# Attention and routed-experts kernel: SP's plane transfers ahead of its loads, an exchange and the gate's columns issued earlier, the experts' first weights spread over iterations 4 to 11

## The chip, the cores and the metric

One core of one Trainium2 chip runs the kernel. The metric is the device time of one execution in microseconds. The kernel before took 621.99 us in the median of three runs (619.0 to 622.39). Five engines work side by side, each on its own queue of instructions and tied to the others by semaphores: PE (TensorE: matrix products), DVE (VectorE), ACT (ScalarE), POOL (GpSimd) and SP (SyncE, which here only issues DMA transfers).

## The reference

The input is 16 sequences of 256 tokens with 256 features. Everything is float32.

```python
# attention, 16 heads of 16
q, k, v = x @ q_w.T + q_b, x @ k_w.T + k_b, x @ v_w.T + v_b     # q and k then rotated by position
probs = softmax(q @ k.T * 16 ** -0.5)
x = layernorm(x + (probs @ v) @ out_w.T + out_b)
# experts: 16 of them, two for each token
p = sigmoid(x @ gate_w.T); p = p / p.sum(-1)
w, idx = top_k(p, 2); w = w / w.sum(-1)
gate, up = split(x @ gate_up_proj[e])                            # for the chosen experts e
y = (silu(gate) * up) @ down_proj[e]
x = layernorm(x + sum over the two of w * y)
```

## The kernel before

**First part: attention, a pipeline over sequences.** A loop of 22 iterations `i` (0 to 21) runs on every engine. Stages of different sequences `b` share an iteration: in iteration `i` PE makes queries and keys of sequence `i` (`fill`, units `qk0` and `qk1`, L1049), the head maxima of sequence `i - 2` (`max_scores`, L1034), the scores of sequence `i - 3` (`scores`, L1022), its values (units `vv0`, `vv1`, L1054) and its weighted sums (`pv`, L1070), and the later stages up to `i - 6`. PE's order in an iteration is fixed by hand: 8 steps of two halves, with one head of `scores`, one of `max_scores` and at most one unit in each half. Both vv units stand in step 0, `qk0` in step 2, `qk1` in step 4. The remaining part of an iteration's work on DVE, ACT and POOL is written after the head (0 to 15) that it follows.

**From products to stacks.** For each sequence and each half `j` (0 queries, 1 keys): DVE multiplies by the cosine (`turn_cos`, L746), ACT copies with the two halves exchanged (`exchange`, L546), POOL multiplies by the sine and adds (`turn`, L434 and L438), ACT casts the sum to a first bf16 plane (`high_plane`, L554), and POOL makes two more planes (`split`, L444 to L448). For `j = 1` of sequences 0 and 1 DVE does `turn` and `split` (`BY_DVE`, L713 to L726). SP then moves the planes into `stacks` (`stack_plane`, L304 to L313, issues at L312): 24 transfers of 64 KB for a sequence, 12 for each `j`. For sequences 0 and 1 ACT issues 6 of the 24 itself (`BY_ACT`, L622). `stacks` has three slots. `max_scores` of sequence `b` runs in iteration `b + 2` and first waits for all 24 transfers of that sequence, which SP issues in iteration `b + 1` (L1030). The running maxima go to `stacks` by a small transfer of ACT (L562), for which `scores` waits.

**SP's queue in an iteration** (L337 to L368) is, in this order:

1. the load of `xT_b` for sequence `i + 1` (L341), which from iteration 3 on waits until `vv1` of sequence `i - 3`, a unit of this same iteration, is filled (L340),
2. from iteration 4 on a wait for the last scores of sequence `i - 4`, a head of the iteration before (L344), which frees the slot of `stacks`, and then the 12 transfers of `j = 0`,
3. from iteration 3 on the load of `xn` (L350), which POOL reads in the next iteration (`residual`, L459),
4. the 12 transfers of `j = 1`,
5. a piece of 512 KB of the experts' first weights `wgu` (L357) where `WGU_AT` names the iteration: four pieces in iteration 0, then one each in 4 to 7,
6. in iterations 5 to 12 a piece of pad rows of 242 KB (L364).

**The gate's columns** are made once, in iterations 1 to 3: PE takes the mean of the gate's weights (L1113, iteration 2, waits for all of the first loads), DVE subtracts (L837, its iteration 1), PE multiplies by the output weights (L1120) and projects the bias (L1124), DVE copies (L841) and adds (L844), PE makes the bias' gate (L1136, L1139) and DVE copies it (L859). In iteration 1 of DVE the subtraction stands behind `split(0, 1)`, both `turn_cos` and `turn(1, 1)`, and `turn(1, 1)` waits for ACT's `exchange(1, 1)`, which ACT issues after head 10. `keep_warm` (L1101) is a row of matmuls without a use for their result.

**Second part.** A short table stage (about 385 to 438 us) sorts tokens by expert, 79 blocks of 128 rows go through the experts (438 to 567 us), and the answers are added and normalised. The weights `wgu` are first read there.

## Time and profile before

| | us |
|---|---|
| median of three runs | 621.99 |
| lowest and highest run | 619.0, 622.39 |
| the profiled execution | 620.43 |
| its span (first to last recorded instruction) | 618.6 |
| iterations 3 to 14 of the attention part, 50.8 to 322.8 us | 272.0 |
| PE busy, of the span | 535.2 (87%) |

All rows below come from the profiled execution. Starts are microseconds from the beginning of its span. A "waited for" row says how long an engine stood idle ahead of an instruction and what ended that. In a timeline, one row merges neighbouring instructions of a kind (x12: twelve), and its duration reaches from the first start to the last end.

### The profile page before, as it was taken

What the parts mean: (1) busy time and instruction counts of PE and PEld (TensorE: products, weight loads), DVE (VectorE), ACT (ScalarE), POOL (GpSimd) and SP (SyncE); (2) the same over time, 40 slices, a digit from 0 to 9 for tenths busy, and PEclk for the clock granted to TensorE, in tenths of its full rate; (3) what the DMA queues carried; (4) which work ended last, traced back from release to release, by engine and by line L of the source; (5) the groups of instructions that cost most, each with busy time, mean ns of one, the idle gap of its engine ahead of it and who ended that gap; (6) DMA issues with size and microseconds to landing.
All of it is one profiled execution on the core that took longest, in us unless ns stands there. A gap on an engine that the chain in (4) does not pass through costs nothing.

```text
span 618.6 us, 13674 instructions
## 1 busy us (share of the span) xinstructions
PE 535.2 (87%) x3803; PEld 399.0 (64%) x3803; DVE 394.8 (64%) x1187; ACT 341.6 (55%) x865; POOL 380.8 (62%) x471
## 2 busy tenths in 40 slices
PE   8288798999999999999999988834799999999792
PEld 7165475676676676667667665523588888887582
DVE  2467475987877887787787985333255555555372
ACT  2214565686687677667668864820355555542053
POOL 7525464587888887787888840653165655656253
PEclk9687898999999999999999997966799999999897
DMA  8731333455654454454354442116355555553893
GB/s 294 194 81 49 90 104 99 115 167 144 178 145 119 135 145 117 128 158 118 100 149 131 109 138 104 54 52 188 103 163 164 163 164 164 164 164 104 317 370 137
DMA packets 97864, 89.42 MB, mean 145 GB/s; under 512 B 8608, under 2 KB 88224, under 8 KB 97408
## 3 DMA queue, kind: packets, MB, share of 16 engines
q1 hardware_dynamic: 88464, 67.62, 37.2%
q0 software_dynamic: 6864, 18.82, 10.2%
q10 hardware_dynamic: 2464, 2.11, 1.2%
q8 instruction: 34, 0.56, 0.4%
q14 instruction: 38, 0.31, 0.2%
HBM read 40.08 MB, written 27.10 MB: 109 GB/s over the span
## 4 chain that ended last, share of the span: by engine, by line
PE 43%; SPq 30%; DMA 9%; issue 7%; POOL 4%; DVE 3%; ACT 1%; ACTq 1%; POOLq 0%; DVEq 0%
SPq L312 27%; PE ps_score L1188 11%; PE ps_unit L1202 6%; PE ps_unit L1054 5%; DMA stacks<-planes 5%; PE ps_max L1034 3%; PE ps_score L1022 3%; PE ps_score L1180 3%; PE ps_score L1215 2%; POOL xs_dram L426 2%; DVE negmax L731 2%; DMA stacks<-mT 2%; PE ps_max L1196 1%; PE ps_unit L1049 1%; SPq L350 1%
## 5 line engine op out<-in xcount | busy, mean ns | idle before, releaser
L731 DVE TENSOR_REDUCE negmax<-ps_max 128x2 f32<-128x512 f32 x256 | 173.3, 685 | 49.9 <-PE ps_max L1034 49.7
L535 ACT ACTIVATE probs<-ps_score 128x512 f32<-128x512 f32 x256 | 148.4, 597 | 46.9 <-PE ps_score L1022 46.2
L509 POOL DMA_INDIRECT ys_dram<-planes,answer_i x79 | 75.7, 959 | 71.3 <-issue 47.5
L1034 PE MATMUL ps_max<-stacks 96*128 96x256 bf16 x512 | 100.4, 278 | 21.7 <-DMA stacks<-planes 17.1
L1022 PE MATMUL ps_score<-stacks 98*128 98x256 bf16 x512 | 100.2, 278 | 4.4 <-DMA stacks<-mT 4.4
L1188 PE MATMUL ps_score<-wgu,V 128*128 x316 | 82.7, 385 | 0.0
L1022 PEld LDWEIGHTS ps_score<-stacks 98*128 98x128 bf16 x512 | 44.7, 99 | 48.5 <-issue 21.4
L426 POOL DMA_INDIRECT xs_dram<-x,slot_i x64 | 63.8, 996 | 16.8 <-issue 15.5
L1034 PEld LDWEIGHTS ps_max<-stacks 96*128 96x128 bf16 x512 | 48.4, 99 | 36.7 <-DMA stacks<-planes 20.7
L1049 PE MATMUL ps_unit<-xT_b,wqk 128*128 128x256 f32 x240 | 56.9, 380 | 1.2 <-DMA bqk_sb<-in_bqk 1.0
L1188 PEld LDWEIGHTS ps_score<-wgu,V 128*128 128x128 f32 x316 | 54.9, 194 | 4.5
L951 DVE COPY V<-ps_max 128x128 f32<-128x128 f32 x79 | 23.1, 292 | 52.9 <-PE ps_max L1196 52.9
L434 POOL TENSOR_TENSOR rope_b<-rope_b,cst 128x512 f32<-128x512 f32 x30 | 38.3, 1277 | 26.9 <-ACT rope_b L546 26.7
L444 POOL TENSOR_TENSOR rope_b<-rope_a,planes 128x512 f32<-128x512 f32 x30 | 34.7, 1158 | 29.7 <-ACT planes L554 29.7
L670 ACT COPY V<-ps_score 128x256 f32<-128x256 f32 x79 | 29.4, 372 | 39.7 <-PE ps_score L1180 39.6
L1049 PEld LDWEIGHTS ps_unit<-xT_b,wqk 128*128 128x128 f32 x240 | 43.1, 190 | 6.9 <-DMA bqk_sb<-in_bqk 1.2
L1202 PE MATMUL ps_unit<-stacks,V 128*128 x158 | 47.3, 381 | 0.0
L676 ACT ACTIVATE V<-ps_score 128x128 f32<-128x128 f32 x79 | 21.9, 278 | 40.8 <-PE ps_score L1188 40.8
L746 DVE SCALAR_TENSOR_TENSOR rope_a<-ps_unit,bqk_sb,cst 128x256 f32<-128x256 f32 x60 | 26.3, 480 | 26.4 <-PE ps_unit L1049 19.6
L438 POOL TENSOR_TENSOR rope_a<-rope_a,rope_b 128x512 f32<-128x512 f32 x30 | 38.1, 1270 | 4.6 <-POOL rope_b L434 0.4
L1054 PE MATMUL ps_unit<-wv,xT_b 128*128 128x272 f32 x128 | 39.3, 434 | 0.0
L546 ACT ACTIVATE rope_b<-ps_unit,bqk_sb 128x256 f32<-128x256 f32 x60 | 24.9, 464 | 24.9 <-DVE rope_a L746 18.2
(178 smaller groups left out, 1004.9 us busy)
## 6 DMA issues: line engine op xcount, KB each, us to landing
stacks<-planes SPq DMA_DIRECT2D x372, 64.0 KB
probs<-xs_dram SPq DMA_DIRECT2D x79, 129.0 KB, 2.2
xT_b<-in_xT SPq DMA_DIRECT2D x16, 256.0 KB, 3.0
wgu<-in_gup SPq DMA_DIRECT2D x8, 512.0 KB, 5.3
xn<-in_x SPq DMA_DIRECT2D x16, 256.0 KB
stacks<-ys_dram SPq DMA_DIRECT2D x3, 1024.0 KB, 11.7
wgu<-ys_dram SPq DMA_DIRECT2D x3, 1024.0 KB, 13.3
out<-x SPq DMA_DIRECT2D x6, 512.0 KB, 4.1
```

The costliest lines, as they stand in the source:

```text
L312: engine.dma_start(stacks[at:QROWS:2 * PAIRS, b % 3, j], planes[:, b % 2, 2 * j + half, l, :]).then_inc(s_stack[b % 3], 16)
L426: pool.indirect_dma_start(out=xs_dram, out_offset=bass.IndirectOffsetOnAxis(ap=slot_i[:, ST * b + t, k:k + 1], axis=0), in_=x1[:, ST * b + ...
L434: pool.tensor_tensor(rope_b[:, two], rope_b[:, two], c("sin").rearrange("p (c t) -> p c t", c=2), ALU.mult).then_inc(s_rope[j], 1)
L509: pool.indirect_dma_start(out=ys_dram, out_offset=bass.IndirectOffsetOnAxis(ap=answer_i[:, u4:u4 + 1], axis=0), in_=yb[:, u4, :], in_offse ...
L535: nc.scalar.activation(probs[:, pair % 4, 2 * (head % 2):2 * (head % 2) + 2], score_bank(b, head).rearrange("p (k t) -> p k t", k=ST), ACT ...
L731: V_.tensor_reduce(negmax[:, :, h // 8, h % 8], ps_max[:, h % 2], X, ALU.max, negate=True).then_inc(s_red, 1)
L1022: mm = T.matmul(score_bank(b, head)[:, kt * S:(kt + 1) * S], stacks[0:SROWS, b % 3, 1, head, kt * P:(kt + 1) * P], stacks[0:SROWS, b % 3, ...
L1034: mm = T.matmul(ps_max[:, head % 2, qt, :], stacks[0:QROWS, b % 3, 0, head, qt * P:(qt + 1) * P], stacks[0:QROWS, b % 3, 1, head, :], star ...
L1049: mm = T.matmul(part(b, j)[:, (n % 2) * S:(n % 2) * S + S], wqk[:, k, n * P:(n + 1) * P], xT_b[:, b % 4, k, :], start=(k == 0), stop=(k == ...
L1054: mm = T.matmul(unit(name)[:, 0:D + E], xT_b[:, b % 4, k, t * P:(t + 1) * P], wv[:, k, :], start=(k == 0), stop=(k == KC - 1))
L1188: mm = T.matmul(ps_score[:, 1, 2 * u, :], xgT[:, u, n, :], wgu_flat[:, n, bass.ds(offset[b], 2 * I)], start=(n == 0), stop=(n == KC - 1))
L1202: T.matmul(ps_unit[:, u, 0:D], interT[:, u, :], wdn_flat[:, bass.ds(offset.pop(b), D)], start=True, stop=True).then_inc(s_y, 1)
```

## The change

It has four parts.

1. SP's iteration becomes: wait for the last scores of sequence `i - 4`, the 12 transfers of `j = 0`, the 12 of `j = 1`, then the `xT_b` load with its wait for `vv1`, then the `xn` load, then weights and pads as before.
2. `WGU_AT` becomes 4 to 11: no piece of the experts' weights in iteration 0, one in each of iterations 4 to 11.
3. For sequences 0 and 1 ACT issues `exchange(i, 1)` directly after `exchange(i, 0)`, after head 5, instead of after `high_plane(i, 0)` and head 10.
4. The gate's columns: DVE subtracts first in its iteration 1, copies and adds before `turn(1, 1)`, and copies the bias' gate at the start of iteration 2. PE makes all products in one go ahead of iteration 2, the output weights' one in `ps_max` instead of `ps_score` and without the wait for ACT's exchange; the bias' gate is no longer made in step 1. The `keep_warm` behind them has 8 calls instead of 4 and comes last.

```diff
@@ -288,7 +288,7 @@
 
         N_W_DMA = 7
         STACK_DMAS = 24
-        WGU_AT = (0, 0, 0, 0, 4, 5, 6, 7)
+        WGU_AT = (4, 5, 6, 7, 8, 9, 10, 11)
         PADS_AT = range(5, 13)
 
         BY_DVE = (0, 1)
@@ -335,22 +335,22 @@
                 sp.dma_start(dst, src).then_inc(s_w, 16)
 
             for i in range(ITERATIONS):
-                if i >= 1 and runs(i + 1, 0):
-                    if i >= 3:
-                        sp.wait_ge(filled["vv1"], i - 2)
-                    sp.dma_start(xT_b[:, (i + 1) % 4], xT_c[:, :, (i + 1) * S:(i + 2) * S]).then_inc(s_xT[(i + 1) % 4], 16)
                 if runs(i, 1):
                     if i >= 4:
                         sp.wait_ge(s_score, H * (i - 3))
                     for l in range(3):
                         stack_plane(sp, i - 1, 0, l)
+                if runs(i, 1):
+                    for l in range(1 if i - 1 in BY_ACT else 0, 3):
+                        stack_plane(sp, i - 1, 1, l)
+                if i >= 1 and runs(i + 1, 0):
+                    if i >= 3:
+                        sp.wait_ge(filled["vv1"], i - 2)
+                    sp.dma_start(xT_b[:, (i + 1) % 4], xT_c[:, :, (i + 1) * S:(i + 2) * S]).then_inc(s_xT[(i + 1) % 4], 16)
                 if runs(i, 3):
                     if i >= 4:
                         sp.wait_ge(s_xb, i - 3)
                     sp.dma_start(xn[:], x_t[:, (i - 3) * ST:(i - 2) * ST, :]).then_inc(s_xn, 16)
-                if runs(i, 1):
-                    for l in range(1 if i - 1 in BY_ACT else 0, 3):
-                        stack_plane(sp, i - 1, 1, l)
                 for n, at in enumerate(WGU_AT):
                     if at == i:
                         chunk, e = n // 4, (n % 4) * (E // 4)
@@ -637,6 +637,8 @@
                     elif head == 5:
                         if runs(i, 0):
                             exchange(i, 0)
+                        if i in BY_DVE:
+                            exchange(i, 1)
                     elif head == 8:
                         if runs(i, 4):
                             turned_out(i - 4, "at", attnT[:])
@@ -646,7 +648,7 @@
                     elif head == 10:
                         if runs(i, 2):
                             maxima_high(i - 2, 0)
-                        if runs(i, 0):
+                        if runs(i, 0) and i not in BY_DVE:
                             exchange(i, 1)
                     elif head == 11:
                         if runs(i, 5):
@@ -825,23 +827,27 @@
             dve.wait_ge(s_wqk, 32)
             dve.wait_ge(s_rot, 16)
             for i in range(ITERATIONS):
+                if i == 1:
+                    dve.wait_ge(s_mean, 1)
+                    for k in range(KC):
+                        V_.tensor_tensor(wv[:, k, D:D + E], ps_score[:, 0, 2, 0:E], gw[:, k, :],
+                                         ALU.subtract).then_inc(s_gate, 1)
                 if i - 1 in BY_DVE:
                     split(i - 1, 1)
                 if i in BY_DVE:
                     turn_cos(i, 0)
                     turn_cos(i, 1)
-                    turn(i, 1)
                 if i == 1:
-                    dve.wait_ge(s_mean, 1)
-                    for k in range(KC):
-                        V_.tensor_tensor(wv[:, k, D:D + E], ps_score[:, 0, 2, 0:E], gw[:, k, :],
-                                         ALU.subtract).then_inc(s_gate, 1)
-                if i == 2:
                     dve.wait_ge(s_wog, 1)
-                    V_.tensor_copy(wo[:, :, D:D + E], ps_score[:, 0, 0, 0:KC * E].rearrange("p (c e) -> p c e", c=KC)
+                    V_.tensor_copy(wo[:, :, D:D + E], ps_max[:, 0, 0, 0:KC * E].rearrange("p (c e) -> p c e", c=KC)
                                    ).then_inc(s_gate, 1)
                     dve.wait_ge(s_bias, 1)
                     V_.tensor_tensor(bo_sb[:], ps_score[:, 0, 2, :], bo_sb[:], ALU.add).then_inc(s_bo, 1)
+                if i in BY_DVE:
+                    turn(i, 1)
+                if i == 2:
+                    dve.wait_ge(s_bog, 1)
+                    V_.tensor_copy(bo_gate[:], ps_score[:, 0, 3, KC * E:KC * E + E]).then_inc(s_gate, 1)
                     setup()
                 for head in range(H):
                     if runs(i, 2):
@@ -854,9 +860,6 @@
                             order_of_chances(i - 5)
                         if runs(i, 0) and i not in BY_DVE:
                             turn_cos(i, 0)
-                        if i == 2:
-                            dve.wait_ge(s_bog, 1)
-                            V_.tensor_copy(bo_gate[:], ps_score[:, 0, 0, KC * E:KC * E + E]).then_inc(s_gate, 1)
                     elif head == 5:
                         if runs(i, 4):
                             weigh(i - 4, 0)
@@ -1114,31 +1117,29 @@
                     mm.then_inc(s_mean, 1)
                     keep_warm(WARM_UP)
                     pe.wait_ge(s_gate, 2)
-                    pe.wait_ge(s_swap[1], 2)
                     for h in range(KC):
                         for k in range(KC):
-                            mm = T.matmul(ps_score[:, 0, 0, h * E:(h + 1) * E], wo_turned[:, k, h * P:(h + 1) * P],
+                            mm = T.matmul(ps_max[:, 0, 0, h * E:(h + 1) * E], wo_turned[:, k, h * P:(h + 1) * P],
                                           wv[:, k, D:D + E], start=(k == 0), stop=(k == KC - 1))
                     mm.then_inc(s_wog, 1)
                     for k in range(KC):
                         mm = T.matmul(ps_score[:, 0, 2, :], bv_cols[:, k], wo[:, k, 0:D], start=(k == 0), stop=(k == KC - 1))
                     mm.then_inc(s_bias, 1)
-                    keep_warm(WARM_UP // 2)
+                    pe.wait_ge(s_bo, 1)
+                    for k in range(KC):
+                        T.matmul(ps_score[:, 0, 3, KC * E:KC * E + E], bo_cols[:, k], wv[:, k, D:D + E],
+                                 start=(k == 0), stop=False)
+                    for k in range(KC):
+                        mm = T.matmul(ps_score[:, 0, 3, KC * E:KC * E + E], bv_cols[:, k], wo[:, k, D:D + E],
+                                      start=False, stop=(k == KC - 1))
+                    mm.then_inc(s_bog, 1)
+                    keep_warm(WARM_UP)
                 if i == 3:
                     pe.wait_ge(s_bo, 1)
                     pe.wait_ge(s_gate, 4)
                     pe.wait_ge(s_setup, 2)
                     pe.wait_ge(s_setup_pool, 5)
                 for step in range(8):
-                    if (i, step) == (2, 1):
-                        pe.wait_ge(s_gate, 3)
-                        for k in range(KC):
-                            T.matmul(ps_score[:, 0, 0, KC * E:KC * E + E], bo_cols[:, k], wv[:, k, D:D + E],
-                                     start=(k == 0), stop=False)
-                        for k in range(KC):
-                            mm = T.matmul(ps_score[:, 0, 0, KC * E:KC * E + E], bv_cols[:, k], wo[:, k, D:D + E],
-                                          start=False, stop=(k == KC - 1))
-                        mm.then_inc(s_bog, 1)
                     for half in range(2):
                         if runs(i, 3):
                             scores(i - 3, 2 * step + half)
```

## Rows read from the trace of the kernel before

**Rows 1.** Waits of PE: line, waited for: us in total, times, longest
```profile
PE ps_max L1034 <- DMA stacks<-planes: 17.1, 12, 4.1
PE ps_score L1120 <- DVE wv L837: 11.9, 1, 11.9
```

**Rows 2.** Waits of SP's queue, the same columns
```profile
SPq L341 <- PE ps_unit L1054: 65.5, 12, 16.9
```

**Rows 3.** Windows: bounds, length, busy us of five engines, PE clock, DMA share, GB/s
```profile
50.70:74.90 24.20, 19.46 (x142) 12.88 (x141) 13.59 (x25) 13.60 (x32) 11.33 (x11) 0.85 0.33 89
74.90:100.90 26.00, 23.23 (x178) 16.18 (x178) 16.53 (x36) 14.36 (x33) 13.67 (x16) 0.89 0.39 103
100.90:123.80 22.90, 22.21 (x180) 15.55 (x180) 18.41 (x45) 15.83 (x38) 12.75 (x14) 0.95 0.39 99
...
322.80:343.60 20.80, 20.67 (x179) 14.82 (x178) 16.49 (x44) 15.33 (x38) 17.80 (x22) 1.00 0.42 114
```

**Rows 4.** The chain that ended last, 208 to 236 us: start, us, what
```profile
209.01 2.32 DMA stacks<-planes
...
213.12 0.92 PE ps_unit L1054 x4
...
222.94 0.92 SPq L350
...
231.25 2.60 DMA stacks<-planes
...
233.90 0.39 PE ps_max L1034 x2
```

**Rows 5.** Timeline of SP's queue, 320.4 to 342.5 us (iteration 15)
```profile
320.39 9.01 SPq L312 DMA_DIRECT2D stacks<-planes  x12
...
330.08 12.42 SPq L312 DMA_DIRECT2D stacks<-planes  x13
```

**Rows 6.** Timeline of PE, 319 to 325 and 340 to 366 us
```profile
321.03 0.39 PE L1022 MATMUL ps_score<-stacks 98*128 98x256 bf16 x2
322.37 0.39 PE L1034 MATMUL ps_max<-stacks 96*128 96x256 bf16 x2 [0.94 <-DMA stacks<-planes]
...
343.24 0.38 PE L1034 MATMUL ps_max<-stacks 96*128 96x256 bf16 x2
```

**Rows 7.** Timeline of all engines, 0 to 45 us
```profile
12.86 0.84 ACT L546 ACTIVATE rope_b<-ps_score,bqk_sb 128x256 f32<-128x256 f32 x2
...
13.06 12.44 SPq L312 DMA_DIRECT2D stacks<-planes  x18
...
13.41 3.70 PE L1101 MATMUL ps_max<-cst 128*128 128x256 f32 x16
...
16.43 5.27 ACTq L312 DMA_DIRECT2D stacks<-planes  x6
...
21.81 0.84 ACT L546 ACTIVATE rope_b<-ps_unit,bqk_sb 128x256 f32<-128x256 f32 x2 [5.41 <-issue]
...
29.06 1.89 PE L1120 MATMUL ps_score<-wv,attn 128*128 128x16 f32 x8 [11.95 <-DVE wv L837]
...
30.79 2.05 PE L1124 MATMUL ps_score<-wo,attnT 128*128 128x256 f32 x4
...
35.58 0.60 PE L1034 MATMUL ps_max<-stacks 96*128 96x256 bf16 x4
```

**Rows 8.** The chain that ended last, 13 to 130 us
```profile
47.60 2.02 DMA stacks<-mT
...
74.98 1.81 PE ps_unit L1054 x4
...
96.11 4.22 DMA stacks<-planes
```

**Rows 9.** Timeline of PE, 50 to 76 us
```profile
74.38 0.61 PE L1034 MATMUL ps_max<-stacks 96*128 96x256 bf16 x2 [4.14 <-DMA stacks<-planes]
```

**Rows 10.** Timeline of SP's queue, 84 to 101 us
```profile
96.77 0.46 SPq L357 DMA_DIRECT2D wgu<-in_gup  x1
```
## The prediction

> **What bounds the kernel now.** I read PE's waits first, as PE is busy for 87% of the span. Inside the attention part it has two large ones: 17.1 us, in 12 pieces, for the transfers of planes into `stacks`, and one of 11.9 us ahead of L1120, for DVE's subtraction of the gate's columns [rows 1]. The waits of SP's queue come second. There the load of `xT_b` stands first, 12 times and 65.5 us, held back by the vv units [rows 2]. The windows by iteration come third. Iteration 15 takes 20.8 us with PE busy for 20.67 of them; iterations 3, 4 and 5 take 24.2, 26.0 and 22.9 us [rows 3]. From 123.8 to 322.8 us lie nine iterations, 6 to 14, which is 22.1 us each.
>
> The chain through iteration 10 shows the loop that makes 22.1: planes land (209.01 + 2.32), PE does a head and both vv units (the second from 213.12), SP's load of `xT_b` is released, 24 plane issues and the `xn` load follow, the last planes land (231.25 + 2.60), and PE goes on at 233.90 [rows 4]. So the period is neither PE's work nor SP's issue time alone, but a ring in which SP starts only when PE's first two units are done.
>
> **What iteration 15 shows.** There is no sequence 16, so SP has no `xT_b` load and no wait for `vv1`, and its order in this iteration is nearly that of the changed kernel. The last scores of iteration 14 end at 321.03 + 0.39 = 321.42 [rows 6]. The first 12 plane issues end at 320.39 + 9.01 = 329.40, then comes `xn`, and the next 12 begin at 330.08 [rows 5]; at the same 0.66 us each ((329.40 - 321.42) / 12) they end at 338.0. With a landing of 2.3 to 4.2 us [rows 4, 8] all planes are there between 340.3 and 342.2. PE asks for them at 343.24, without a wait. From 322.37, where it had waited 0.94, that is 20.87 us [rows 6]. This is the price of an iteration that PE's own work bounds, with 17.80 us of POOL, 16.49 of DVE and 15.33 of ACT beside it [rows 3].
>
> **Part 1, SP's order.** In the changed order the 24 planes are issued from 0 to 15.9 us after the last scores. Then come the loads: `xT_b` and the weights at 0.46 each (the row is that of the weights, and the load is taken alike) [rows 10], `xn` and a piece of pads at no more than 0.92 each [rows 4], together 2.8 us at most. SP is free at 18.7 and the next last scores come at 20.87, so its queue has 2.2 us to spare, and the planes 1.6 to 3.5 us. What is moved back: `xT_b` is issued at 16 us and read in step 2 of the next iteration, some 25 us after the same mark; `xn` is issued behind it, and POOL reads it after its `split` of the next iteration. Both have more room than the longest landing of 4.2. SP's new wait at the head of its queue is that for the last scores, which is there before and is met as soon as PE gets there. Next late is then PE itself. Nine iterations: 199.0 - 9 x 20.87 = 11.2 us. Bounds: if all of PE's waits for planes stayed, 0; at PE busy 20.67 instead of 20.87, 13.0.
>
> **Iterations 3 to 5.** Iteration 3 loses its wait of 4.14 us ahead of iteration 4 [rows 9]: SP now starts sequence 2 when ACT's first plane is there, in iteration 2, and not after `vv1` of iteration 3. The vv unit behind that wait ran for 1.81 us, against 0.92 in the steady part [rows 8, 4]: half the clock, 1.2 instead of 2.4 GHz. The mean granted clock was 0.89 in iteration 4 and 0.95 in iteration 5 [rows 3]. Without the waits that start them both should fall to 20.87: 26.0 - 20.9 = 5.1 and 22.9 - 20.9 = 2.0. Sum for the three: 11.2 us. If the clock drops for another reason and stays as it is, the two iterations give only their waits, some 3 to 4 us instead of 7.
>
> **Parts 3 and 4, the start.** Today ACT issues six planes (16.43 + 5.27) before it can do `exchange(1, 0)` at 21.81, so `exchange(1, 1)`, DVE's `turn(1, 1)`, the subtraction and L1120 at 29.06 are all late; PE enters iteration 2 at about 35.5 [rows 7]. After the change the subtraction needs only the mean, whose matmuls lie just before the `keep_warm` of 13.41, and DVE is free of `turn(0, 1)` by then, because its exchange moves from 12.86 to behind DVE's cosine products. So PE goes on when that `keep_warm` ends, at 17.11. The products cost at most what they cost today at half clock: 1.89 + 2.05, some 1.1 for the bias' gate (eight products as narrow as those of L1120, taken at half of it, 0.9, with DVE's copies between, 0.2), then a `keep_warm` of 3.70: 25.9 at the latest, 24 at full clock [rows 7]. DVE's copy and sum move ahead of `turn(1, 1)` and cost under a microsecond there. They are hidden: that `turn` feeds planes of sequence 1, whose last issue by SP is at about 38.4 whatever DVE does.
>
> What is late next is the planes of sequence 0. SP's 18 issues run from 13.06 to 25.50 [rows 7] and are not moved: they wait for ACT's first plane, which waits for POOL. With a landing of 2.4 they are there at 27.9. PE enters iteration 2 at 27.9 instead of 35.4: 7.5 us. The clock may take some of it back. PE then has been idle for 2 to 4 us, and after 4.14 us of idle time it ran at half clock [rows 9, 8]. In iteration 2 one `qk0` unit lies on the chain, which would cost about 1.7 us more at half clock. I take that: 7.5 - 1.7 = 5.8, with 7.5 and 3.0 as ends. The Trainium skill ("TensorE: Matmul & The Clock Gate", section "What's actually happening") says that the gate's default is the low clock and that activity releases it. By that rule a longer `keep_warm` ahead of a wait helps only as far as it reaches to the wait's end, and here it ends before; the slow vv unit behind the 4.14 us agrees.
>
> Iteration 3 then begins at 49.6 (47.60 + 2.02 [rows 8]) - 5.8 = 43.8. It needs the planes of sequence 1, which SP ends issuing at 25.5 + 0.5 + 18 x 0.69 = 38.4 and which land at about 40.8: 3 us of room.
>
> **Part 2, the weights.** The four pieces leave iteration 0 (one issue 0.46 [rows 10], hidden, as SP then waits for ACT's plane) and come back in iterations 8 to 11, at the end of SP's round, where it has 2.2 us left. I count nothing. They go through the same DMA engines as the planes that follow; the DMA share in iteration 5, with a piece behind iteration 4, was 0.39, and 0.42 in iteration 15 with none [rows 3].
>
> **Sum.** 5.8 (start) + 4.1 + 5.1 + 2.0 (iterations 3 to 5) + 11.2 (6 to 14) = 28.2 us. From iteration 15 on nothing changes. The span goes from 618.6 to 590.4, and with the 1.8 us around it 592.2 stands against 620.43. The median of the runs is 1.6 above the profiled execution, which would give 593.8. I forecast 593.0.
>
> **The rivals.**
> - *Half of it.* PE's waits go, but something in the shorter period takes their place: the small transfers of maxima, POOL, or planes that land as late as 4.22 in each iteration. Then the steady part gives 5 instead of 11.2, and iterations 3 to 5 some 8: 602. For it: POOL has 17.80 of 20.8 us [rows 3]. Against it: iteration 15 has all this and ran at 20.87.
> - *Loads ahead of the planes.* `xT_b`, `xn`, weights and pads, 1.2 MB, now stand in one block just before the next sequence's planes. If SP's plane issues are held up behind them by more than 2.2 us plus the planes' 1.6, each iteration waits for the rest. At 3 us beyond that nothing is won in iterations 4 to 11 (8 x 1.3 = 10 us lost of the gain, 603). The Trainium skill ("DMA: Bandwidth & Descriptors", section "Queues, rings and completion order") says that each DMA engine takes the descriptors of one ring in order, which is the mechanism of this rival; the loads stand ahead of planes in the kernel before too, and there the planes still went out at 0.66 us each.
> - *Slower than before.* The same mechanism at a higher price: the issue of a plane goes from 0.66 to over 0.9 us for the whole iteration. Then SP's round is 24 x 0.9 + 2.8 = 24.4 us, and twelve iterations at 24.4 instead of 22.1 cost 27.6, while start and iteration 3 give 9.9: 620.4 + 27.6 - 9.9 = 638. It decides from a round of 22.9, which is 0.84 us for an issue. The dearest plane issues of the trace, at the start beside heavy loads, are 0.69 us (12.44 / 18) [rows 7], which speaks against it.
> - *It does not do what it says.* The planes of `j = 0` could be held by the wait for the last scores, or by POOL's `split`, for as long as `vv1` held them. Then only the start is won: 614 to 616. Iteration 15 speaks against it.
>
> **Chances.** Full effect 0.66 (588 to 597), half of it 0.15, loads ahead 0.10, start alone 0.05, slower 0.04. The range takes the full effect with its bounds (590.4 - 1.7 - 1.8 + 1.8 is about 588.5) and most of the two partial cases: 588 to 602. A difference of 0.5%, 3 us, is about what a measurement of this kernel can tell from no change. Faster by more 0.94, within it 0.02, slower 0.04.
>
> **What would show it.** Right: in the changed profile PE has no or nearly no wait for planes from iteration 4 on, iterations 6 to 14 take 20.8 to 20.9 us each, SP's wait moves from L341 to the plane issues and to PE's scores, PE's first `max_scores` starts at about 28 with a wait for planes ahead of it, the granted clock in iterations 4 and 5 is 1.0. Wrong: waits for planes of over 1 us that remain, a start of iteration 2 later than 30, plane issues of over 0.7 us in iterations 5 to 12, or a new wait of PE for `xT_b`.

## The result and the profile after

The changed kernel takes 596.15 us in the median of four runs (592.43 to 599.59), the kernel before 621.75 beside it. The ratio is 0.9589, with a 95% interval of 0.9526 to 0.9651. The profiled execution is the fastest of the four: 592.43 us, span 590.6. The forecast was 593.0 (588 to 602), and 590.4 for the span. That the spans agree within 0.2 us is in part luck: the terms have to be compared one by one. Here and below medians are of all executions; a ratio and its interval use the fast ones alone, those within 1.5% of the fastest execution of the same kernel.

The windows by iteration of the changed kernel, in the columns of [rows 3]: iterations 2, 3, 4, 5, then 15, and at last 17.

```profile
31.00:49.80 18.80, 14.66 (x55) 8.50 (x56) 12.68 (x23) 2.89 (x7) 7.94 (x7) 0.68 0.45 116
49.80:69.60 19.80, 19.20 (x142) 12.89 (x141) 13.25 (x25) 13.21 (x32) 10.92 (x10) 0.88 0.32 85
69.60:90.10 20.50, 20.50 (x177) 14.76 (x176) 16.04 (x34) 14.10 (x34) 12.35 (x12) 1.00 0.48 129
90.10:111.00 20.90, 20.77 (x180) 14.91 (x179) 17.19 (x46) 15.71 (x39) 13.83 (x18) 1.00 0.50 136
...
300.00:320.90 20.90, 20.77 (x179) 14.88 (x178) 18.55 (x48) 15.86 (x39) 17.97 (x23) 1.00 0.44 116
...
338.80:356.70 17.90, 17.00 (x161) 11.71 (x161) 15.18 (x43) 12.95 (x32) 7.12 (x12) 1.00 0.52 165
```

Iterations 3, 4 and 5 take 19.8, 20.5 and 20.9 us instead of 24.2, 26.0 and 22.9, and iterations 4 and 5 run at the full clock. Iterations 6 to 14 lie between 111.0 and 300.0, 21.0 us each instead of 22.1. Iteration 2, on the other hand, takes 18.8 us instead of 15.3, at a mean clock of 0.68.

What PE and SP waited for in the changed kernel (line, waited for: us in total, times, longest) answers to [rows 1, 2]:

```profile
PE ps_max L1037 <- DMA stacks<-planes: 5.0, 1, 5.0
PE ps_score L1025 <- DMA stacks<-mT: 2.2, 4, 0.9
```

```profile
SPq L312 <- PE ps_score L1025: 35.2, 13, 4.5
```

All twelve waits for planes are gone, and so is the wait of 11.9 us for the gate's columns. A new wait of 5.0 us for planes stands ahead of iteration 2. SP now waits 35.2 us for the last scores, with its round done.

The difference of 28.0 us between the two profiled executions, by stretch (from PE's first vv matmul of an iteration to the next; 50.56, 123.64 and 322.6 us before, 49.64, 110.84 and 299.81 after):

| stretch | forecast | measured |
|---|---|---|
| up to iteration 3 | 5.8 | 0.9 |
| iterations 3 to 5 | 11.2 | 11.9 |
| iterations 6 to 14 | 11.2 | 10.0 |
| iterations 15 and 16 | 0 | -0.1 |
| iteration 17 | 0 | 5.9 |
| the rest | 0 | -0.6 |

Two terms are off by about 5 us each and cancel: the start brought less, and iteration 17, of which nothing was expected, brought 5.9. The experiments take the parts one at a time and then go after these two.

### The profile page after: what moved, and what is told of

Read it like the earlier page. It is cut to its first block, busy times and chain, and to the rows that moved or that the text cites. A ratio compares the mean times of both kernels' runs of the same rounds, so it can differ in the third digit from the quotient of the medians.

```text
span 590.6 us, 13689 instructions
## 1 busy us (share of the span) xinstructions
PE 532.7 (90%) x3811; PEld 399.7 (68%) x3811; DVE 402.4 (68%) x1187; ACT 340.9 (58%) x865; POOL 380.5 (64%) x471
## 4 chain that ended last, share of the span: by engine, by line
PE 60%; POOL 15%; issue 8%; DMA 6%; DVE 5%; SPq 4%; ACT 1%; POOLq 0%; ACTq 0%; DVEq 0%
PE ps_score L1189 12%; PE ps_unit L1052 7%; PE ps_score L1025 6%; PE ps_unit L1203 6%; PE ps_max L1037 6%; POOL xs_dram L426 4%; PE ps_unit L1057 4%; PE ps_score L1073 3%; PE ps_score L1181 3%; DMA stacks<-mT 3%; PE ps_unit L1073 2%; DVE negmax L733 2%; PE ps_score L1216 2%; POOL rope_b L434 2%; SPq L312 2%
## 5 line engine op out<-in xcount | busy, mean ns | idle before, releaser
L733 DVE TENSOR_REDUCE negmax<-ps_max 128x2 f32<-128x512 f32 x256 | 172.1, 684 | 21.9 <-PE ps_max L1037 21.4
L1025 PE MATMUL ps_score<-stacks 98*128 98x256 bf16 x512 | 98.7, 275 | 2.2 <-DMA stacks<-mT 2.2
L1037 PEld LDWEIGHTS ps_max<-stacks 96*128 96x128 bf16 x512 | 48.9, 99 | 22.3 <-DVE negmax L733 9.6
L1052 PE MATMUL ps_unit<-xT_b,wqk 128*128 128x256 f32 x240 | 61.8, 404 | 0.9 <-DMA bqk_sb<-in_bqk 0.9
L434 POOL TENSOR_TENSOR rope_b<-rope_b,cst 128x512 f32<-128x512 f32 x30 | 38.3, 1277 | 22.8 <-ACT rope_b L546 22.5
L1052 PEld LDWEIGHTS ps_unit<-xT_b,wqk 128*128 128x128 f32 x240 | 46.2, 203 | 7.5 <-DMA bqk_sb<-in_bqk 1.2
L678 ACT ACTIVATE V<-ps_score 128x128 f32<-128x128 f32 x79 | 21.9, 278 | 40.9 <-PE ps_score L1189 40.9
L444 POOL TENSOR_TENSOR rope_b<-rope_a,planes 128x512 f32<-128x512 f32 x30 | 35.2, 1174 | 12.4 <-ACT planes L554 12.4
L1181 PE MATMUL ps_score<-cst,probs 128*128 128x128 f32 x158 | 31.0, 279 | 7.9 <-DMA probs<-xs_dram 7.9
## 6 DMA issues: line engine op xcount, KB each, us to landing
wgu<-ys_dram SPq DMA_DIRECT2D x3, 1024.0 KB, 13.4
```

The lines of the kernel that those rows point to most:

```text
L434: pool.tensor_tensor(rope_b[:, two], rope_b[:, two], c("sin").rearrange("p (c t) -> p c t", c=2), ALU.mult).then_inc(s_rope[j], 1)
L733: V_.tensor_reduce(negmax[:, :, h // 8, h % 8], ps_max[:, h % 2], X, ALU.max, negate=True).then_inc(s_red, 1)
L1025: mm = T.matmul(score_bank(b, head)[:, kt * S:(kt + 1) * S], stacks[0:SROWS, b % 3, 1, head, kt * P:(kt + 1) * P], stacks[0:SROWS, b % 3, ...
L1037: mm = T.matmul(ps_max[:, head % 2, qt, :], stacks[0:QROWS, b % 3, 0, head, qt * P:(qt + 1) * P], stacks[0:QROWS, b % 3, 1, head, :], star ...
L1052: mm = T.matmul(part(b, j)[:, (n % 2) * S:(n % 2) * S + S], wqk[:, k, n * P:(n + 1) * P], xT_b[:, b % 4, k, :], start=(k == 0), stop=(k == ...
L1181: mm = T.transpose(ps_score[:, 0, 2 * u, n * P:(n + 1) * P], xg[:, u8, n * P:(n + 1) * P], ident)
```

## Experiments

They fall into four groups, each with its own executions of the kernel before: `order_alone`, `start_alone`, `weights_alone` and `after_weights_back` (median of before 619.68), the two `down_later` kernels, `after_warm` and `after_exchange_back` (617.63), `load_between`, `down_later_filled` and `down_later_start` (618.82), and `act_planes_held` (618.85). Kernels of different groups are best compared by their ratios. The changed kernel has only the four executions of the result. The kernel before spreads by 10 us (612.3 to 623.4 in the 17 executions of the first group), so differences below 2 us between two kernels are read from the traces, not from the medians, and each trace is of a single execution.

**Part 1 alone**, SP's order, on the kernel before.

```diff
 (SP, kernel before)
-   xT_b load; planes j = 0; xn load; planes j = 1
+   planes j = 0; planes j = 1; xT_b load; xn load
```

> The kernel before with part 1 alone (SP's planes ahead of its loads). My theory: PE's waits for planes go from iteration 4 on, so iterations 3 to 14 give 20 to 22 us, and the start gives nothing: span 597 to 599, time 599 to 601 (ratio 0.965). In the changed kernel's profile 5.9 us more came from iteration 17, where the small transfer of maxima does not wait behind the 2 MB load of the down weights; if that belongs to SP's order it is here too and the time is 594 to 595; if it is chance it is here or not. Rival, that the start is what starts the gain: the time is above 610.

Measured: 597.33 us (595.03 to 600.9) against 619.68, ratio 0.9688 (0.9622 to 0.9753). That is below the 599 to 601 expected and above the 594 to 595 of the other case. The start is as before (iteration 3 at 51.05), PE has no wait for planes left, and iterations take 19.7, 20.6, 21.2 and 21.9 us and then 20.9 each: by iteration 15 it is 20.9 us ahead of the kernel before. Iteration 17 took 22.2 us here. So SP's order carries most of the change, by the medians 22 us of 26, and the rival that the start is what begins the gain falls.

**One load alone.** Of part 1 only the `xT_b` load moves, to between the planes of `j = 0` and `xn`. This run already has the hold on the down weights that is explained below, and is to be compared with the kernel before with that hold: 613.45, ratio 0.9947, of another group.

```diff
 (SP, kernel before with the hold)
-   xT_b load; planes j = 0; xn load; planes j = 1
+   planes j = 0; xT_b load; xn load; planes j = 1
```

> The kernel before with the hold on the down weights, and of part 1 only the xT_b load moved, from ahead of the planes to between the planes of j = 0 and xn; xn stays ahead of j = 1. My theory: the only thing in SP's old order that cost time is the wait for vv1 ahead of the first plane; behind 12 planes it is long met. So PE's waits for planes go from iteration 4 on as with the whole part, and the time is 22 us below the kernel with the hold alone: 591 to 593. Rival, that each load ahead of a plane counts: the load and xn still cost 0.46 + 0.46 us of SP in each iteration, PE's waits stay in part, 596 or more.

Measured: 591.21 us (589.48 to 593.04), ratio 0.9599 (0.9545 to 0.9653) to the kernel before without the hold. It is 22.2 us below the kernel before with the hold, as expected. PE has no wait for planes left, and iterations 6 to 14 take 20.9 us (one 21.1), with `xn` still in the middle of the planes. In its timeline of SP's queue the 12 issues of `j = 0`, the load, `xn` and the next planes follow each other with one gap of 0.5 us:

```profile
217.04 8.33 SPq L312 DMA_DIRECT2D stacks<-planes  x12
225.41 0.45 SPq L346 DMA_DIRECT2D xT_b<-in_xT  x1
226.37 0.37 SPq L350 DMA_DIRECT2D xn<-in_x  x1
226.79 8.09 SPq L312 DMA_DIRECT2D stacks<-planes  x12
```

The whole gain of part 1 is one wait, the one for `vv1`, that no longer stands ahead of the first plane. The loads' own issue time between planes costs nothing that can be seen. Where all loads stand in one block, as in the changed kernel, a transfer of maxima is sometimes late behind them: the one that ACT issues at 126.83, beside 1.2 MB of loads from SP, takes 4.87 us to land, against 2.08 for the one at 46.62, and PE waits 0.42. Between iterations 4 and 15 eight of the nine profiles with this block have one to three such waits of PE, of 0.2 to 1.3 us; `load_between` and the four profiles in the old order have none.

**Parts 3 and 4 alone**, the exchange and the gate's columns, on the kernel before (the hunks of the change for ACT, DVE and PE).

> The kernel before with parts 3 and 4 alone (exchange and gate's columns). My theory: PE enters iteration 2 some 4 us earlier, runs its two query and key units there at half clock, and is then held by SP's old order in iterations 3 and later: 0 to 3 us less, 618 to 622 (ratio 0.995 to 1.0). Rival, that the earlier start carries through by itself: 5 us or more, 616 or less.

Measured: median 616.7 us against 619.68. One execution took 604.52 us and the other five 614.65 to 618.87, so there is no interval; the fast one has no trace, and what made it fast is open. The median lies between the 618 to 622 expected and the 616 or less of the rival. In its trace iteration 3 begins at 48.19, 2.4 us before the kernel before, and the old order holds PE after that (waits for planes of 4.31 and 1.79 us at 72.0 and 96.9, and ten more of 0.5 to 1.3). The mechanism is as expected; how much of the 2.4 us reaches the end of the kernel isn't shown.

**Part 2 alone**, and **part 2 undone**, the experts' first weights.

```diff
-        WGU_AT = (0, 0, 0, 0, 4, 5, 6, 7)
+        WGU_AT = (4, 5, 6, 7, 8, 9, 10, 11)
```

> The kernel before with part 2 alone (the experts' first weights in iterations 4 to 11). My theory: within 1 us of the kernel before, since the four pieces of iteration 0 lie in a stretch in which SP waits for ACT, and the late ones in iterations with room in the DMA engines. Rival, that pieces ahead of the planes cost in iterations 8 to 11 where SP has no room in the old order: 2 us slower (4 x 0.5), 624.

Measured: 617.4 us (609.05 to 621.79) against 619.68, ratio 0.9958 (0.9905 to 1.0012): no difference that can be told.

> The changed kernel with the weights back in iterations 0 and 4 to 7. My theory: the landing of sequence 0's planes decides when PE enters iteration 2; with 2 MB of weights in the same engines ahead of them it is at 31 us or up to 2 us later, the rest is unchanged: 596 to 598 against the changed kernel's 596. Rival, that the weights at the start are in no one's way: same as the changed kernel within 0.5 us. Second rival, that the blocks of loads in iterations 8 to 11 cost something in the changed kernel: up to 1.5 us faster than it.

Measured: 595.66 us (590.15 to 597.79), ratio 0.9666 (0.9603 to 0.9729), against 0.9589 (0.9526 to 0.9651) for the changed kernel: the intervals overlap. In its trace PE enters iteration 2 at 28.66, earlier than the changed kernel's 30.97 and not later. So nothing shows the 2 MB at the start in anyone's way, and the expected direction was wrong; of the 2.3 us, 1.6 are there when SP's first plane leaves (13.18 instead of 14.75), which is taken up at the end of this section.

**The exchange back** (part 3 undone).

```diff
                     elif head == 5:
                         if runs(i, 0):
                             exchange(i, 0)
-                        if i in BY_DVE:
-                            exchange(i, 1)
...
-                        if runs(i, 0) and i not in BY_DVE:
+                        if runs(i, 0):
                             exchange(i, 1)
```

> The changed kernel with exchange(i, 1) of sequences 0 and 1 back behind head 10 (part 3 undone). My theory: DVE's turn(0, 1) and ACT's six issues come 2 us later, SP's 18 issues of sequence 0 decide the entry into iteration 2 all the same (they start from ACT's plane of j = 0), so it is at 30 to 31 us and the time is that of the changed kernel within 1 us. Rival, that ACT's six are what lands last: 1.5 to 2.5 us slower.

Measured: 594.76 us (590.4 to 598.14), ratio 0.9618 (0.9572 to 0.9664): as the changed kernel. But PE enters iteration 2 at 27.07 and not at the 30 to 31 expected, and the time is reached in another way. Planes of sequence 0 land 1.7 us after SP's last issue (12.83 + 12.50, and PE goes on at 27.07) instead of 3.3 us. Then PE waits 4.62 us for DVE:

```profile
27.07 0.61 PE L1035 MATMUL ps_max<-stacks 96*128 96x256 bf16 x4 [0.36 <-DMA stacks<-planes]
...
31.57 3.47 DVE L731 TENSOR_REDUCE negmax<-ps_max 128x2 f32<-128x512 f32 x5
32.30 1.20 PE L1035 MATMUL ps_max<-stacks 96*128 96x256 bf16 x4 [4.62 <-DVE negmax L731]
```

DVE is late because `turn` and `split` of sequence 1 come ahead of its first reduction. This wait is what part 3 removes, and the slower landing is what it costs.

**Why the landing is slower.** In the changed kernel ACT issues its six planes of sequence 1 beside SP's last ones of sequence 0:

```profile
14.75 12.90 SPq L312 DMA_DIRECT2D stacks<-planes  x18
26.12 3.98 ACTq L312 DMA_DIRECT2D stacks<-planes  x6
30.97 1.04 PE L1037 MATMUL ps_max<-stacks 96*128 96x256 bf16 x4 [5.00 <-DMA stacks<-planes]
```

```diff
 (ACT, changed kernel with the hold)
+                                if i == 2:
+                                    act.wait_ge(s_stack[0], 16 * STACK_DMAS)
                                 stack_plane(act, i - 1, 1, 0)
```

> The changed kernel with the hold on the down weights, and ACT's six plane transfers of sequence 1 held until all planes of sequence 0 have landed. In the changed kernel they are issued beside SP's last ones of sequence 0 (26.1 to 30.1 us), and these landed 3.3 us after their last issue; with the exchange back behind head 10 ACT's six went out later and the landing took 1.7 us. My theory: ACT's six in the same DMA engines delay the landing on which PE waits. Held, PE enters iteration 2 1.5 us after SP's last issue instead of 3.3 and iteration 3 begins 1 to 1.5 us earlier: 587.5 against 588.7 (and from the same first plane). Rival, that the landing is late because of SP's own next transfers: no change of it, PE waits 3.3 us after the last issue again.

Measured: 588.28 us (585.64 to 589.76), ratio 0.9496 (0.9452 to 0.9541). SP's 18 issues take 12.49 us instead of 12.90, and PE goes on 1.83 us after them:

```profile
12.82 12.49 SPq L312 DMA_DIRECT2D stacks<-planes  x18
27.12 4.18 ACTq L312 DMA_DIRECT2D stacks<-planes  x6
27.14 0.61 PE L1040 MATMUL ps_max<-stacks 96*128 96x256 bf16 x4 [3.10 <-DMA stacks<-planes]
```

The landing is as the theory had it, against the rival. In this profile iteration 3 begins at 45.04 instead of 49.50 in that without the hold on ACT, of which 1.9 us are there when SP's first plane leaves. Some of it is lost again in iterations 7 and 8 (22.3 and 21.9 us), each with a wait for maxima at its end, of 1.32 and 1.0 us. The median is only 0.4 us below that without the hold on ACT, and the intervals of the ratios overlap: a gain in time isn't shown. The Trainium skill ("DMA: Bandwidth & Descriptors", section "Issuing engines are not separate DMA queues") says that transfers of different issuing engines run on the same 16 DMA engines and interleave; the 1.5 us here agree.

**Iteration 17.** In the kernel before, PE waits 4.08 us there for the 8 KB transfer of maxima, and then runs at half clock. SP issues the 2 MB load of the down weights just ahead of it (SP's queue, ACT's queue, and the chain that ended last):

```profile
365.38 0.75 SPq L368 DMA_DIRECT2D stacks<-in_down  x1
366.21 0.62 ACTq L562 DMA_DIRECT2D stacks<-mT  x1
366.21 7.41 DMA stacks<-mT
```

In the changed kernel the same two issues stand as close, but PE waits 0.91 us:

```profile
342.44 0.37 SPq L353 DMA_DIRECT2D xn<-in_x  x1
342.86 0.92 SPq L368 DMA_DIRECT2D stacks<-in_down  x1
343.54 0.62 ACTq L562 DMA_DIRECT2D stacks<-mT  x1
```

Over the eight profiles without a hold iteration 17 took 23.8 and 17.9 (the two kernels), 22.2, 22.8, 22.0, 18.4, 21.8 and 22.9 us, with the 2 MB ahead of the small transfer in all. The distance between the two issues doesn't decide it: at 0.67 to 0.68 us it took 17.9 and 18.4 us in two profiles and 21.8 to 22.2 in three. I hold the 2 MB until the small transfer has landed:

```diff
                     sp.wait_ge(s_score, H * (B - 2))
+                    sp.wait_ge(s_mrows[1], 16 * (B - 1))
                     sp.dma_start(wdn, down.rearrange("e p h -> p e h")).then_inc(s_experts, 16)
```

> The kernel before with the same hold. My theory: iteration 17 falls from 23.8 to 17.9 us, the rest is untouched: 5 to 6 us less than the kernel before (ratio 0.991). So that much of the profiled difference of 28.0 us was not of the change. Rival, that the weights then come too late for the experts at 438 us: no, they have 60 us; that iteration 17 is long for another reason: no change.

Measured: 613.45 us (610.4 to 617.82) against 617.63, ratio 0.9947 (0.991 to 0.9984). That is 3 to 4 us, less than the 5 to 6 expected, in an interval that just excludes no change.

> The changed kernel, with the 2 MB load of the down weights in iteration 17 held until the transfer of maxima of that iteration has landed. My theory: whether that small transfer (8 KB) gets ahead of the 2 MB in the DMA engines is a matter of tenths of a microsecond; in the profile of the changed kernel iteration 17 took 17.9 us, in that of the kernel with SP's order alone 22.2. Held back, it takes 17.8 to 17.9 always, so the median falls by 2 to 4 us (592 to 594) and the spread of the runs shrinks from 7 us. Rival, that the order of the three parts together makes iteration 17 short: no change of the median beyond 1 us.

Measured: 588.71 us (586.72 to 591.22), ratio 0.9526 (0.9489 to 0.9564). In both, iteration 17 is the same:

```profile
361.30:378.60 17.30, 17.21 (x162) 11.66 (x161) 15.15 (x43) 12.88 (x33) 7.13 (x12) 1.00 0.53 170
```

```profile
338.30:355.60 17.30, 17.21 (x163) 11.65 (x162) 14.90 (x42) 12.62 (x32) 7.12 (x12) 1.00 0.54 170
```

The first row is that of the kernel before with the hold, the second that of the changed one. So the 5.9 us of iteration 17 are not of the change: the changed kernel's profiled execution happened to have the short one. In all six profiles with the hold, of old and new kernels, iteration 17 takes 17.3 to 17.6 us. The median of the changed kernel falls by 7.4 us with the hold, to below the 592 to 594 expected, and by the ratios only by 4 us, with intervals that just overlap; iteration 17 alone can give at most 5.6 (22.9 to 17.3). Its executions lie closer together (4.5 instead of 7.2 us from lowest to highest, of six and of four).

**The clock in iteration 2.** After the wait of 5.00 us the two query and key units of the changed kernel take almost twice their time, against 1.89 at full clock. The granted clock was 0.50 from 31.0 to 34.1 and 0.51 under the first unit, 1.00 between the units (37.7 to 40.7), and 0.55 under the second:

```profile
34.16 3.61 PE L1052 MATMUL ps_unit<-xT_b,wqk 128*128 128x256 f32 x8
40.76 3.34 PE L1052 MATMUL ps_unit<-xT_b,wqk 128*128 128x256 f32 x8
```

```diff
                     mm.then_inc(s_bog, 1)
-                    keep_warm(WARM_UP)
+                    keep_warm(2 * WARM_UP + 2)
```

> The changed kernel with 18 instead of 8 keep_warm calls behind the gate's products (4.6 us more, to about the landing of sequence 0's planes). My theory: PE ran its two query and key units of iteration 2 at half clock (3.4 and 3.2 us instead of 1.7) because it had been idle for 5.0 us; kept busy they take 1.7 each and iteration 3 begins 2.5 to 3 us earlier, and all of it reaches the end, as iteration 4 then is PE-bound: 593 (or 3 us below the changed kernel). Rival, that the planes of sequences 1 and 2 then hold PE instead: iteration 3 begins earlier but iteration 4 does not, 596.

Measured: 592.34 us (591.31 to 597.2), ratio 0.9601 (0.956 to 0.9643). The median is where it was expected, but the trace shows that the reason wasn't: the ratio is that of the changed kernel, and iteration 3 begins only 0.7 us earlier, at 48.92. The wait was down to 0.63 us. The clock stayed at 1.00 through the row of matmuls and the first heads, up to 33.4, with PE busy for 1.59 of the 3.2 us before, and was 0.53 under the unit. So the idle time ahead of iteration 2 can't be the only reason for the slow units:

```profile
22.23 8.02 PE L1104 MATMUL ps_max<-cst 128*128 128x256 f32 x36
33.47 3.58 PE L1052 MATMUL ps_unit<-xT_b,wqk 128*128 128x256 f32 x8
40.04 3.33 PE L1052 MATMUL ps_unit<-xT_b,wqk 128*128 128x256 f32 x8
```

Next, work without use inside iteration 2, one matmul behind each head. It writes `ps_score`, so a wait for ACT's exchange is put ahead of it, which doesn't hold PE (the planes come later).

```diff
 (PE, changed kernel with the hold)
                     keep_warm(WARM_UP)
+                    pe.wait_ge(s_swap[1], 2)
...
                         if runs(i, 2):
                             max_scores(i - 2, 2 * step + half)
+                        if i == 2 and (step, half) != (0, 0):
+                            T.matmul(ps_score[:, 0, 0], ident, cst[:, 0:S], start=True, stop=True)
```

> The changed kernel with the hold on the down weights, and in iteration 2 one matmul without use (128x256 float32) behind each head of max_scores, in PE's idle time between DVE's reductions. The theory that PE's idle time ahead of iteration 2 makes its clock fall has failed: with keep_warm up to 0.63 us before the planes the two query and key units still took 3.6 and 3.3 us. New theory: it is the thin work inside iteration 2; filled, the two units take 1.7 each and iteration 3 begins 2 to 3 us earlier: 586 against 588.7 without. Rival: the filling stands in the way of the heads (15 x 0.46 us, some of it not in idle time): iteration 2 gets no shorter, 588 to 590.

Measured: 588.96 us (583.76 to 591.47), ratio 0.9557 (0.9493 to 0.9622), no gain. After a wait of 4.95 us the clock was at 0.50 here too, from 29.5 to 35.0. It rose during the first unit (0.84 from 35.0 to 37.2) and stayed at 1.00 up to iteration 3:

```profile
34.99 2.24 PE L1053 MATMUL ps_unit<-xT_b,wqk 128*128 128x256 f32 x8
40.78 1.89 PE L1053 MATMUL ps_unit<-xT_b,wqk 128*128 128x256 f32 x8
```

What they gained, the filling took: from PE's entry (29.5) to iteration 3 (48.04) it is 18.5 us, as in the changed kernel (30.97 to 49.64, 18.7). Iteration 3 took 17.3 instead of 19.8 us, with the clock up from its start, but the medians show nothing of these 2.5 us, and why not is open. Both the theory and its rival had a part: without the filling the clock fell again inside the iteration and with it it didn't, and filling is not free.

**The first unit of all.** In six of fourteen profiles, of old and new kernels alike, the very first query unit took 3.6 to 3.8 us instead of 2.0, and SP's first plane left at 14.5 to 14.8 instead of 12.8 to 13.4.

```diff
-            for _ in range(4 * WARM_UP):
+            for _ in range(5 * WARM_UP):
```

> The changed kernel with the hold on the down weights, and 40 instead of 32 first matmuls before the first loads land. In half of the profiles so far the very first query unit ran at half clock (3.78 us instead of 1.99) and SP's first plane left at 14.7 instead of 13.0 us. My theory: which of the two is decided by how the clock stands when the loads land, and eight more matmuls (0.9 us at half clock, up to the landing at 5.5) keep it up always: the median falls by 0.5 to 1.5 us to about 587.5 and the spread shrinks. Rival, that the level is chance whatever stands ahead: no change.

Measured: 588.9 us (587.61 to 592.03), ratio 0.957 (0.9515 to 0.9624): no gain in the median, against 588.71 without the edit. Its profile had the fast unit, but so had others without the edit; whether it is chance stays open.

## Why the prediction was right where it was, and where it missed

- **SP's order** ("SP starts only when PE's first two units are done"): right, mechanism and size. Iteration 15 of the kernel before was a fair sample of the changed order: 20.87 us read there, 20.9 in every undisturbed iteration after. Iterations 6 to 14 take 189.0 us instead of 199.0, which is 21.0 each; the 0.13 us over the sample, 1.2 in all, are mostly two iterations of 21.4 and 21.5 us, and 0.42 and 0.47 of that are waits for late transfers of maxima, of which the rival *half of it* had warned. The term was 11.2, and 10.0 is measured.
- **Iterations 3 to 5**: 11.2 forecast, 11.9 measured. The clock was 1.00 in 4 and 5, as said.
- **The start**: this is the step that failed in size, and one sign of being wrong that the prediction named, "a start of iteration 2 later than 30", came. "PE enters iteration 2 at 27.9 instead of 35.4" was 31.0, and "one `qk0` unit lies on the chain, which would cost about 1.7 us" was two units and 3.2 us (3.61 + 3.34 - 2 x 1.89); in three other profiles with the new start only the first unit was slow. The reason given, idle time ahead, held for the clock of 0.50 at the entry, but not for the units: `after_warm` all but removed the idle time and they were as slow. Of the 3.1 us on the entry, 1.7 are the slow first unit, which the kernel before shows in other runs as well, and the other 1.4 are the landing of 3.3 instead of 2.4 us and 0.4 us in SP's issues, which go when ACT's six planes are held. With the first unit equal in both, iteration 3 begins 2.4 to 3.2 us earlier (48.19 and 47.34 against 50.56; 49.64 against 52.07), so the term is about 2.5 instead of 5.8. That is just outside the ends of 3.0 and 7.5 that I gave it, and the 0.9 of the profiled execution is far outside.
- **The rest of the kernel** ("from iteration 15 on nothing changes"): true of the change, but the profiled execution of before carried 6 us that many executions don't have in full. That execution had a landing of 7.41 us for a transfer of maxima in its chain, and I didn't ask what it was made of. Without these 5.9 us the span would have been 596.5. That the forecast of the span came out to 0.2 us is this piece of luck.
- **Part 2**: nothing, as forecast. Of the rivals, "half of it", "loads ahead" and "slower" had plane issues or waits that would grow; 24 planes took 16.0 to 17.1 us in iterations 4 to 14 of the changed kernel (0.67 to 0.71 each). One round, of 17.09 us in iteration 5, is just over the 0.7 us for an issue named as a sign of being wrong, and PE waited for no plane. So none of them came at its size.

```profile
130.13 16.34 SPq L312 DMA_DIRECT2D stacks<-planes  x24
146.52 0.46 SPq L349 DMA_DIRECT2D xT_b<-in_xT  x1
147.03 1.19 SPq L353 DMA_DIRECT2D xn<-in_x  x1
148.26 0.47 SPq L357 DMA_DIRECT2D wgu<-in_gup  x1
148.77 0.61 SPq L364 DMA_DIRECT2D xs_dram<-in_pads  x1
```

From 130.13 to 149.38 SP's round is full, 19.3 us instead of the 18.7 forecast, and the next planes go at 151.49. Over the six full rounds from 109.27 on SP had 1.8 to 2.5 us to spare, against 2.2 forecast.

By the medians, 596.15 against 593.0. The start's 3.3 us too many would make that up, but only the fastest of the four executions has a trace, so it isn't shown. In the range's working, 590.4 - 1.7 - 1.8 + 1.8 is 588.7, not 588.5, which changes nothing.

## What to carry to other kernels

Look in an in-order queue for a wait that its own next work doesn't need and that closes a ring through another engine; moving one load behind twelve transfers gave 22 of 26 us here, and its own issue time didn't matter. An iteration of the same trace in which that wait happens to be absent is the best price for the edit. And before two profiles are compared, ask of each long wait whether it is there in every execution: a small transfer beside a 2 MB load was worth some 4 to 5 us or almost nothing with the issues the same 0.7 us apart, and one more wait ahead of the large load removed it in all six profiles.

## What was not expected of the hardware

- An 8 KB transfer issued 0.7 to 2 us behind a 2 MB one from another engine was late in all eight profiles, but not alike: PE went on 4.3 and 4.8 us after its issue in two (waits of 0.91 and 1.44 us) and 6.7 to 7.5 us in six (waits of 3.3 to 4.1). What decides it is open.
- PE's granted clock fell inside an iteration of thin work at 33.4, 3.2 us after a long row of matmuls had ended, though no idle time in between was longer than 0.63 us. With the iteration filled it rose once, 5.5 us after the entry, and stayed up. In the kernel before the same iteration had a mean clock of 0.94, right behind a row of matmuls at 0.56. Which work ahead of it decides this, these runs don't settle.
- Six transfers of 64 KB from ACT beside SP's last ones moved their landing from 1.8 to 3.3 us. SP's issues went from 0.69 to 0.72 us each (12.49 and 12.90 for 18), but `order_alone` took 13.24 us for them with ACT's six at 29.40, behind them, so ACT's transfers are not the only reason for slow issues.
